# A graph attention kernel: layer 0's second layer-norm statistics made by ScalarE instead of VectorE

### What is the reference?

```python
def _layernorm(x, axis=-1, eps=1e-05):
    m = jnp.mean(x, axis=axis, keepdims=True)
    v = jnp.var(x, axis=axis, keepdims=True)
    return (x - m) / jnp.sqrt(v + eps)

h = jnp.maximum(_layernorm(x), 0.0)
x = x + L0(h, adj, ...)   # 8-head attention over neighbours, elu, MLP 512-256-128-256-512
h = jnp.maximum(_layernorm(x), 0.0)        # the norm that the change touches
x = x + L1(h, adj, pairs, ...)  # softmax of a few pair scores, then a weighted sum of neighbours
```

### What does the change do?

ScalarE makes, per tile, the sum of x2 (a Copy with an accumulated sum), the negated mean, and the sum of squares about the mean (a Square with that bias and an accumulated sum). VectorE's two statistics operations go. The Sqrt takes the sum of squares with a scale of 1/512. ScalarE's Sqrt and layer-1 input and VectorE's norm each come one step of i later. The ring has 36 rows instead of 37, and a scratch row `passed` is new.

```diff
--- before.py
+++ after.py
@@ -48,14 +48,14 @@
 AWAY = TILES - XS
 SEQ = tuple((j + AWAY) % TILES for j in range(TILES))
 BSEQ = tuple(SEQ[j] // QUAD for j in range(0, TILES, QUAD))
-RING = 37
+RING = 36
 GSEMS = 10
 
 FAR = 5000.0
 NEGBIG = 1.0e30
 ALPHA = 0.2
 EPS = 1e-5
-ARENA = RING * ROW + 9728
+ARENA = RING * ROW + 10240
 SELF_SCORE = 1e-7
 
 
@@ -311,13 +311,15 @@
         z3 = main([2, QUAD * P])
         elu_tmp = [main([D]) for q in both]
         h2_sb = [main([D]) for n in range(QUAD)]
+        passed = main([D])
         score_e = [sb(f"score_e{n}", [P, SLOTS, HEADS]) for n in both]
         row_max = sb("row_max", [P, HEADS])
         prob = [sb(f"prob{q}", [P, SLOTS, HEADS]) for q in both]
         prob_sum = sb("prob_sum", [P, HEADS])
         prob_inv = sb("prob_inv", [P, HEADS])
-        x_stats = sb("x_stats", [P, 6])
-        x_mv = sb("x_mv", [P, QUADS, QUAD, 2])
+        x2_sum = sb("x2_sum", [P, TILES])
+        x2_sq = sb("x2_sq", [P, TILES])
+        x2_neg = sb("x2_neg", [P, TILES])
         x_std = sb("x_std", [P, QUADS, QUAD])
         ln2_scale = sb("ln2_scale", [P, TILES])
         ln2_shift = sb("ln2_shift", [P, TILES])
@@ -1222,9 +1224,22 @@
                         s.activation(z3[:, m, :], bank[2 + m][:], ACT.Relu, bias=b3_sb[:, m:m + 1]
                                      ).then_inc(z3_ready, 1)
 
+            def spread2(t):
+                one = slice(t, t + 1)
+                act.wait_ge(x2_ready, t + 1)
+                if t >= 1:
+                    act.wait_ge(var2_ready, 3 * t)
+                s.activation(passed, x_row(t), ACT.Copy, accum_out=x2_sum[:, one]).then_inc(var2_ready, 1)
+                act.wait_ge(var2_ready, 3 * t + 1)
+                s.activation(x2_neg[:, one], x2_sum[:, one], ACT.Copy, scale=-1.0 / D).then_inc(var2_ready, 1)
+                act.wait_ge(var2_ready, 3 * t + 2)
+                s.activation(passed, x_row(t), ACT.Square, bias=x2_neg[:, one], accum_out=x2_sq[:, one]
+                             ).then_inc(var2_ready, 1)
+
             def std2(b):
-                act.wait_ge(var2_ready, QUAD * (b + 1))
-                s.activation(x_std[:, b, :], x_mv[:, b, :, 1], ACT.Sqrt, bias=eps_col[:, 0:1]).then_inc(std2_ready, 1)
+                act.wait_ge(var2_ready, 3 * QUAD * (b + 1))
+                s.activation(x_std[:, b, :], x2_sq[:, b * QUAD:(b + 1) * QUAD], ACT.Sqrt, bias=eps_col[:, 0:1],
+                             scale=1.0 / D).then_inc(std2_ready, 1)
 
             def layer1_input(t):
                 act.wait_ge(ln2_ready, t // QUAD + 1)
@@ -1234,7 +1249,7 @@
                              scale=ln2_scale[:, t:t + 1]).then_inc(h2_made, 1)
 
             probabilities(0)
-            for i in range(TILES + 18):
+            for i in range(TILES + 19):
                 if 1 <= i <= TILES:
                     elu_part(i - 1)
                 if 0 <= i - 5 < TILES:
@@ -1243,10 +1258,12 @@
                     mlp_relu((i - 5) // QUAD, (i - 5) % QUAD)
                 if i + 1 < TILES:
                     probabilities(i + 1)
-                if i >= 13 and (i - 13) % QUAD == 0 and (i - 13) // QUAD < QUADS:
-                    std2((i - 13) // QUAD)
-                if 0 <= i - 14 < TILES:
-                    layer1_input(i - 14)
+                if 0 <= i - 11 < TILES:
+                    spread2(i - 11)
+                if i >= 14 and (i - 14) % QUAD == 0 and (i - 14) // QUAD < QUADS:
+                    std2((i - 14) // QUAD)
+                if 0 <= i - 15 < TILES:
+                    layer1_input(i - 15)
 
             for n in both:
                 act.wait_ge(hit_turned, n + 1)
@@ -1640,15 +1657,12 @@
                     dve.wait_ge(x_early, 16 * GT)
                 link(v.tensor_tensor(bank[5 + t % 2][:], bank[5 + t % 2][:], b4_row[:], ALU.add))
                 v.tensor_tensor(x_row(t), bank[5 + t % 2][:], x_row(t), ALU.add).then_inc(x2_ready, 1)
-                dve.wait_ge(x2_ready, t + 1)
-                link(v.bn_stats(x_stats[:], x_row(t)))
-                v.bn_aggr(x_mv[:, t // QUAD, t % QUAD, :], x_stats[:]).then_inc(var2_ready, 1)
 
             def norm(b):
                 four = slice(b * QUAD, (b + 1) * QUAD)
                 dve.wait_ge(std2_ready, b + 1)
                 link(v.reciprocal(ln2_scale[:, four], x_std[:, b, :]))
-                v.scalar_tensor_tensor(out=ln2_shift[:, four], in0=x_mv[:, b, :, 0], scalar=-1.0,
+                v.scalar_tensor_tensor(out=ln2_shift[:, four], in0=x2_neg[:, four], scalar=1.0,
                                        in1=ln2_scale[:, four], op0=ALU.mult, op1=ALU.mult).then_inc(ln2_ready, 1)
 
             def hits_count():
@@ -1736,8 +1750,8 @@
                     elu(i - 1)
                 if 0 <= i - 10 < TILES:
                     add_to_x(i - 10)
-                if i >= 14 and (i - 14) % QUAD == 0 and (i - 14) // QUAD < QUADS:
-                    norm((i - 14) // QUAD)
+                if i >= 15 and (i - 15) % QUAD == 0 and (i - 15) // QUAD < QUADS:
+                    norm((i - 15) // QUAD)
                 if i == 3:
                     hits_count()
                 if i == 5:
```

### Where does the old version spend its time?

One profiled execution on the slowest core, in us unless ns is written; L12 is line 12 of the kernel. 1 busy time (PEld: TensorE's weight loads), 2 busy tenths in 40 slices (PEclk: granted clock), 3 DMA queues, 4 the chain that ended last, 5 costly groups with the idle time before them and its releaser, 6 DMA issues. The chain is left out here.

```text
span 913.4 us, 8352 instructions
## 1 busy us (share of the span) xinstructions
PE 603.1 (66%) x2112; PEld 330.3 (36%) x2112; DVE 591.6 (65%) x1575; ACT 284.7 (31%) x590; POOL 582.5 (64%) x571
## 2 busy tenths in 40 slices
PE   2888873967721437898498787881384786729673
PEld 2544441534411434554265454430131332214231
DVE  4589999799995747997778877860270434522421
ACT  4575554545510102234144343442020111110110
POOL 7878760060277777777777777234647777777772
PEclk9899896989975778999699899995686978969887
DMA  9999999979988958788777777225534667755562
GB/s 283 330 350 344 346 347 396 353 263 384 368 258 248 165 165 252 209 244 230 218 239 227 211 201 207 94 80 200 172 91 121 193 213 243 227 180 174 177 186 92
DMA packets 100837, 211.88 MB, mean 232 GB/s; under 512 B 24120, under 2 KB 25909, under 8 KB 100786
## 3 DMA queue, kind: packets, MB, share of 16 engines
q0 software_dynamic: 39008, 110.48, 41.8%
q1 hardware_dynamic: 57170, 92.18, 30.4%
q10 hardware_dynamic: 4608, 8.65, 2.6%
HBM read 187.04 MB, written 31.52 MB: 239 GB/s over the span
## 5 line engine op out<-in xcount | busy, mean ns | idle before, releaser
L1050 POOL DMA_INDIRECT arena<-table,idx_all x188 | 188.4, 1002 | 57.3 <-issue 56.7
L1429 PE MATMUL bank<-arena 128*128 128x512 f32 x312 | 163.7, 686 | 90.3 <-DMA arena<-table,idx_all 73.6
L1096 POOL DMA_INDIRECT arena<-table,idx_all x156 | 157.7, 1011 | 47.6 <-issue 45.7
L1510 DVE FIND_INDEX8 arena<-ones,arena 128x8 uint32<-128x520 f32 x256 | 177.4, 694 | 0.0
L1312 PE MATMUL bank<-arena 128*128 128x512 f32 x256 | 129.8, 654 | 36.4 <-ACT arena L1133 36.4
L1429 PEld LDWEIGHTS bank<-arena 128*128 128x128 f32 x312 | 67.0, 220 | 186.9 <-issue 158.6
L1353 PE MATMUL bank<-ident,arena 128*128 128x128 f32 x752 | 94.9, 286 | 53.5 <-DVE arena L1623 53.5
L1006 POOL DMA_INDIRECT pair_adj<-in_adj_dram,pair_idx x80 | 102.1, 1276 | 25.6 <-issue 24.7
L1353 PEld LDWEIGHTS bank<-ident,arena 128*128 128x128 f32 x752 | 89.3, 149 | 73.1 <-DVE arena L1623 66.4
L1806 DVE TENSOR_TENSOR bank<-bank,x_all 128x512 f32<-128x512 f32 x32 | 22.3, 696 | 132.1 <-PE bank L1429 132.0
L1623 DVE TENSOR_TENSOR arena<-arena,bank 128x2048 f32<-128x2048 f32 (+8 forms) x32 | 105.2, 3287 | 1.1
(11 more groups left out here) (212 smaller groups left out, 806.4 us busy)
## 6 DMA issues: line engine op xcount, KB each, us to landing
arena<-in_adj_dram SPq DMA_DIRECT2D x31, 2048.0 KB, 15.5
table<-arena ACTq DMA_DIRECT2D x32, 264.0 KB, 6.2
x_all<-in_x_dram SPq DMA_DIRECT2D x32, 256.0 KB, 11.9
arena<-table,idx_all POOLq DMA_INDIRECT x344, 3.8
x_dram<-x_all SPq DMA_DIRECT2D x12, 256.0 KB, 3.6
x_all<-x_dram SPq DMA_DIRECT2D x12, 256.0 KB, 3.8
arena<-in_adj_dram SPq DMA_DIRECT2D x2, 1024.0 KB, 8.9
score_dram<-zeros SPq DMA_DIRECT2D x8, 256.0 KB, 5.9
```

Source lines behind the costliest of these rows:

```text
L1050: g.indirect_dma_start(ring[:, at + k, :], None, table0, bass.IndirectOffsetOnAxis(ap=idx_all[:, s, column:column + 1], axis=0), bounds_ch ...
L1096: g.indirect_dma_start(ring[:, RING1[j] + k, 0:D], None, table1, bass.IndirectOffsetOnAxis(ap=idx_all[:, t, k:k + 1], axis=0), bounds_chec ...
L1429: last = mm(bank[j % 4][:], edge_diag[j % 2][:, k, :], ring[:, RING1[j] + k, 0:D], start=(k == 0), stop=(k == caps(t) - 1))
L1510: found_at = v.max_index(found[u][:, g, :], ones8[:], adj_sb[b][:, g, :])
```

### How long did it take before?

| | value |
|---|---|
| time, median of 3 runs | 913.93 us (913.63 to 916.48) |
| the profiled execution: time, span | 915.72 us, 913.4 us |
| mean granted TensorE clock | 0.856 |
| busy share of the span: PE, DVE, ACT, POOL | 66%, 65%, 31%, 64% |
| busy in 500 to 550 us: PE, DVE, ACT, POOL | 38.60, 40.77, 20.01, 38.41 us |
| bn_stats, bn_aggr on DVE, mean of one, 400 to 620 us | 695 ns, 182 ns |
| the two adds on DVE, mean of one, 400 to 620 us | 688 ns, 691 ns |
| layer-1 input on ACT, mean of one, 400 to 620 us | 802 ns |
| table load of ACT, one | 1283 ns |

### Did it help?

The kernel needs nearly the same time, 0.49% more.

| | before | after |
|---|---|---|
| median of 7 runs each, one chip | 915.04 us (913.63 to 916.74) | 920.19 us (917.50 to 923.71) |
| span of the profiled execution | 913.4 us | 916.9 us |
| busy in 305 to 560 us: POOL, DVE, ACT | 195.23, 194.40, 84.32 us | 195.38, 180.42, 112.11 us |

The ratio is 1.0049, with a 95% interval of 1.0031 to 1.0066: slower by about half a per cent. A second set of runs gave 920.21 us against 915.77 us, ratio 1.0046 (1.0030 to 1.0063). Four executions in the first of these sets took 947 to 3318 us; they are in the medians given but not in the ratios.

The account below looks back on a forecast made before the run. The prediction took GpSimd's gathers to bound all but layer 0's drain, where ScalarE's last Sqrt comes 7.3 us later, less about 0.9 us from VectorE's shorter work: net +6.4, giving 920.3 us, range 916.5 to 924.5.

Parts of the forecast that it names:

- Gathers bound the rest: Layer 0's steady part and all of layer 1: GpSimd's back-to-back gathers set the time, so VectorE's lighter load buys nothing.
- The ring of 36: Ring cut from 37 rows: costs nothing; layer 0 keeps its places, layer 1's last few tiles move, waits met long before.
- ScalarE's queue in the drain: From the W1 Relu at 598.97 us: 26.7 us of ScalarE work without idle time, last Sqrt 7.3 us later.
- The nine spreads: Layer 0's drain: ScalarE's three statistics operations per tile, for tiles 23 to 31, at 1.82 us each, 16.4 us.
- The four Relus: Layer 0's drain: four Relu operations in ScalarE's work before its last Sqrt, about 2.6 us.
- The head start of 0.9 us: Before the last aggregates: VectorE's shorter work brings the start of ScalarE's drain work forward by about 0.9 us.
- The 16.4 us behind that Sqrt move unchanged.: From ScalarE's last Sqrt to the first layer-1 gather: 16.4 us, moving with the Sqrt and keeping its length.

### Why was the prediction right, and where it was off?

The main cause: the change lengthens the drain of layer 0, the stretch from the last layer-0 gather to the first layer-1 gather, from 64.03 to 69.20 us, and ScalarE's work on the statistics of about the last dozen tiles does it. Behind the first MLP Relu of the last four tiles ScalarE runs without a gap for 25.4 us up to its last Sqrt, where it took 19.1 us before with waits in between; a tile with its statistics and its layer-1 input costs it 2.39 us. With only the statistics of tiles 20 to 31 put back on VectorE no loss could be measured (ratio to the kernel before 1.0006, interval 0.9996 to 1.0016). With those twelve alone on ScalarE the kernel was slower (1.0022, interval 1.0008 to 1.0035), and the drain had 3.78 of the 5.17 us. With ScalarE's first pass, of 0.76 us, made twice for every tile, the ratio to the kernel before was 1.0112 (interval 1.0082 to 1.0143), and the last Sqrt came 8.0 us later than in the changed kernel, which is that price some eleven times.

Point by point:

- **Gathers bound the rest.** The forecast said that VectorE's lighter load buys nothing while GpSimd gathers. The traces agree. ScalarE was busy for 84, 112 and 121 us of the 255 us from 305 to 560 us in the kernel before, the changed one and the one with the pass made twice, and GpSimd was busy for 195.2, 195.4 and 195.5. From the first gather of layer 0 to the last it took 304.2 us before and 304.0 and 304.1 us in two profiles of the changed kernel; with the pass made twice it took 304.1, and with no statistics on either engine 303.9.
- **The ring of 36 and the later steps.** The forecast said that the ring costs nothing. Together with the later steps, and the statistics left on VectorE, it gave a ratio of 1.0008, interval 0.9987 to 1.0028: no cost that could be measured.
- **ScalarE's queue in the drain.** The forecast added up ScalarE's work from the Relu at 598.97 us to the last Sqrt as 26.7 us, against the 19.1 us that this took before. It took 25.4 us. Two terms were too large. The nine spreads, taken at 1.82 us each or 16.4, took 15.6: three of them, ahead of a Sqrt or its table load, took 1.81 to 1.82, and six took 1.69 to 1.70, since the layer-1 input behind them starts before the spread's last operation has ended. The four Relus, taken as 2.6, took 2.3. There is also a slip in the sum: 598.97 + 26.7 is 625.7 and not 625.4, so by its own terms the forecast had 7.6 us here and not 7.3. The stretch grew by 25.4 - 19.1 = 6.3 us.
- **The head start of 0.9 us.** The forecast had the lighter VectorE bring the drain's start forward by 0.9 us. This step failed: the Relu came 28.80 us after the last gather, against 28.54. With no statistics on either engine it came after 27.58, and with only tiles 20 to 31 on ScalarE after 27.48, so about 1 us is there, and the change's own spreads use it up. The spread of tile 19 stands ahead of an Exp that VectorE waits for, which comes 1.70 us later than with that spread on VectorE.
- **"The 16.4 us behind that Sqrt move unchanged."** This step failed too, by 1.4 us: they shrank to 15.0. It is the reason why a last Sqrt 6.6 us later made the first gather only 5.2 us later. Why they shrank is argued in the last section and not shown.

The predicted 920.3 us agrees with the measured 920.19 more closely than its steps allow, and that is luck. The forecast summed -0.9 + 7.3 + 0 = +6.4 us; the traces show +0.3 + 6.3 - 1.4 = +5.2. And it added its 6.4 us to 913.93, the median of three runs, where seven runs gave 915.04. The two errors, of 1.2 and 1.1 us, cancel. The mechanism, ScalarE's queue in the drain, is the one that the runs show.

The gain and the price can be told apart. With no statistics at all the kernel took 3.4 us less than before. ScalarE's spreads on top of that took 920.21 - 912.41 = 7.8 us. VectorE's two operations cost 0.88 us a tile and were partly hidden behind TensorE, for which VectorE's adds waited 1.89, 1.06 and 2.11 us at 600.69, 604.12 and 608.60 us in the kernel before. ScalarE's cost 1.69 us, on an engine that also has the Relus and the layer-1 inputs there.

On the table loads, the Trainium skill ("ScalarE: Activation LUTs", section "What ACT_TABLE_LOAD costs") gives about 1283 ns for the load. The trace agrees: 1.28 us each. Both kernels make 15 loads. Copy, Square and Relu run in the drain without a load of their own. But as ScalarE's Sqrt comes one step later, one Sqrt with its two loads, at 566.85 and 569.89 us before, falls behind the last gather, at 575.90 and 578.21 us. The kernel with the later steps alone has this too, and lost nothing that could be measured.

### What carries over to other kernels?

Before moving work from a busy engine to an idle one, split the span by what bounds each stretch. An average of 31% busy says little about a drain: there ScalarE was busy for 42% before the change and for 83% after it, and became what the others wait for. The work that cost 0.88 us a tile on VectorE costs 1.69 us on ScalarE, the dozen tiles of the drain pay for it, and moving the other twenty gained nothing that could be measured. Where a queue is in order, look also at what stands behind the moved work: here a spread ahead of an Exp that VectorE waits for made that Exp 1.70 us later.

### What did the runs show of the hardware?

**Scatters land late while two large loads run.** When the last x2 (the output of layer 0) is ready, SyncE starts two loads of 1 MB each, the weights of layer 1 (kernel after):

```profile
617.24 0.46 SPq L948 DMA_DIRECT2D arena<-in_wqt_dram  x1
617.74 0.51 SPq L949 DMA_DIRECT2D arena<-in_wkt_dram  x1
```

The same trace by stretches, first before the loads, then during them (the last two columns are the DMA share and GB/s):

```profile
615.00:620.00 5.00, 0.00 (x0) 0.00 (x0) 1.79 (x3) 4.87 (x14) 1.94 (x2) 0.63 0.38 99
620.00:625.00 5.00, 0.00 (x0) 0.00 (x0) 0.34 (x2) 4.37 (x12) 1.95 (x2) 0.50 0.98 305
625.00:630.00 5.00, 0.00 (x0) 0.00 (x0) 0.00 (x0) 2.44 (x3) 2.74 (x3) 0.50 0.92 366
```

and what it says of the scatters of the layer-1 input, first of the 11 issued from 570 to 616 us and then of the 8 from 617 to 634 us:

```profile
DMA to landing us min/median/max: 2.7/2.7/3.1
...
DMA to landing us min/median/max: 2.7/4.2/8.4
```

A scatter lands after 2.7 us in the median and at most 3.1 us before the loads, and after up to 8.4 us beside them. In the kernel before, the five scatters issued behind the last Sqrt took 6.4 us in the median.

The first weight load starts 0.56 us before the last Sqrt in the kernel before, 6.29 before it in the changed one, and 9.14 with the pass made twice, while with no statistics it starts 0.39 us after it. From the last Sqrt to the first layer-1 gather it takes 16.39, 14.99, 13.22 and 18.15 us. The later the Sqrt stands in the load, the fewer of the last scatters meet it, which fits the 1.4 us that the change got back. It does not explain every tenth: with the later steps alone the load starts 0.57 us before the Sqrt, and the stretch is 16.99 us. No run moved the loads alone, so this cause is argued and not shown. The Trainium skill says that the queues of GpSimd and of the other issuers feed the same 16 engines, and that each engine takes its internal queues in turn ("DMA: Bandwidth & Descriptors", section "SWDGE vs HWDGE vs iDMA"). By that rule the scatters share the engines with the loads; the DMA share of 0.98 and 0.92 in those rows agrees with shared engines that are nearly full, and no run here shows the turns.

**The accumulated sum has its own instruction.** Each pass with a sum is followed by a read of the accumulator, 0.18 to 0.19 us in the rows from 615 to 616 us above, so the two passes of one spread carry 0.37 us of it.
